# Four graph layers on one core: element offsets in the item table, flat views, registers without copies, relation sums added two items late

## The chip, the cores and the metric

The kernel runs on one core of a Trainium2 chip. The metric is the device time of one execution in microseconds, lower is better. A core has a matrix engine (PE, with its weight loads shown as PEld), a vector engine (DVE), a scalar engine (ACT), GpSimd (POOL) and a queue for transfers (SP). Each works through an instruction queue of its own, and they meet at semaphores. Instructions that a queue carries out itself (register loads, register arithmetic, waits) are written PEldq, DVEq or ACTq in the rows, and are not counted as busy time.

## The reference

A graph of 3125 nodes with 256 features and 50000 edges sorted by destination goes through four layers, each followed by a residual or a layer norm:

```
x = layernorm(x + relu(segment_sum((x @ W20[rel])[src] * weight, dst)))        # relations
x = layernorm(x + relu(x @ W + segment_sum((x @ M)[src], dst)))                # convolution
x = layernorm(x + attention(x, src, dst, edge_type_8, node_type))              # softmax over the edges of a node
x = layernorm(x + two graph convolutions with residual weights)
```

Two stages are of interest here. The relation sum adds, for each edge, a gathered row of 256 numbers to the row of its destination node. The attention adds, for each edge, a row weighted by an exponential of a score, with a running maximum per destination node.

## The kernel before, in words

The edges are sorted on the chip into cells. Pairs of 128-edge tiles are cut into 220 **items**: an item is one pair of edge tiles against one window of 128 destination nodes. A table `m.items`, built by DVE at the end of the sort stage (L514 to L522), holds four small integers for each item: its slot in the ring of gathered rows, how many pairs must have arrived, its window, and its slot in a second ring that the attention uses. What an item reads and writes depends on the data, so every engine that handles an item loads these integers into registers (`ItemRegisters.load`, L659, one TENSOR_LOAD for the fields that it asks for, always for the item after the present one). `take` (L662) then copies a register with `snap`, and the copy is used in a wait or in an address.

An address is worked out on the engine's own queue: `window(buf, t, ...)` takes row `t` of a buffer, so the queue multiplies the number by the row's width, multiplies by four bytes and adds the buffer's start; for the second half of a pair it adds one first. In the profile such a string of register arithmetic is one FUSED_REGOPS, and a copy is a MOVE unless it was drawn into the FUSED_REGOPS.

**Relation stage** (`aggregate_relations`, about 885 to 1824 us). POOL gathers rows into a ring of 16 pairs, and SP relays which pairs have arrived and releases slots once PE has multiplied them. DVE makes two one-hot matrices for an item (L1038), PE multiplies them with the two gathered tiles into one of three PSUM banks (L1014), and DVE adds the bank to the window's sum (L1046). DVE's order in an iteration is: one-hots of item i, register load, add of item i - 1, then the wide one-hots of the cells. PE waits for the one-hots, for the add of three items ago, and for the rows.

From item 13 on the same two engines also build a table of edge counts (`CellBuild`), 490 steps spread over the remaining items, 2 or 3 per item. For one step DVE makes a wide one-hot (L1271, four buffers) and, for each batch of four, narrow ones (L1265, two buffers); PE loads two registers of the step (L1073), takes them (L1076, L1079) and multiplies into one of two pairs of banks (L1173); ACT copies a finished cell out (L1207) and stores it.

The part of PE's program for an item, which the change touches:

```
slot = regs.slot(i)                          # L1009, a MOVE at L662
pe.wait_ge(onehot_ready, i + 1)
pe.wait_ge(added, i + 2)                     # L1011
pe.wait_ge(m.arrived, regs.need(i))          # a second MOVE; the wait is on a register's value
for j in (0, 1):
    mm = pe.matmul(bank(m, i % BANKS, 0, D), m.onehot[:, 2 * k + j, :], window(m.g, slot + j, 0, D), ...)
regs.load(i + 1)                             # L659
for c in cells.items(i):
    cells.tensor(pe, c)
```

**Edge stage of the attention** (`attention_edges`, about 2500 to 3440 us). A pipeline 21 items deep over all engines. PE spreads query rows to edges (L1669), spreads maxima (L1724), sums weighted rows (L1712); DVE multiplies (L1852), makes masks (L1843), reduces (L1861), weighs (L1967), adds (L1987), keeps the maxima (L1936); ACT weighs the other half (L1802). PE takes a window twice for the two halves of an item, and each take is a copy of its own.

Of the kernel before, what the change touches and what calls it, by code (L numbers as in the profile page):

```python
# [29 lines left out]
P = 128  # L30
# [201 lines left out]
def sort_and_relation_table(nc, m, a):  # L232

    with ExitStack() as ctx:
# [173 lines left out]
        def _(dve):  # L408
# [101 lines left out]
            step(nc.vector.tensor_scalar(step_f[:, :], item_f[:, 1, :], float(PAIRS - LAST_PAIRS), 2.0 * RING,  # L510
# [4 lines left out]
            step(nc.vector.tensor_copy(m.items[:, :, I_WIN], item_f[:, 0, :]))  # L515
# [6 lines left out]
            step(nc.vector.tensor_tensor(m.items[:, :, I_KV], item_f[:, 1, :], item_f[:, 0, :], ALU.subtract))  # L522
# [36 lines left out]
            step(nc.vector.tensor_scalar(m.cell_items[:, :, 0], cell_n_items[:, :], 2.0, float(CELL_BANK), ALU.mult, ALU.add))  # L559
# [45 lines left out]
I_SLOT, I_NEED, I_WIN, I_KV = range(4)  # L605
# [40 lines left out]

class ItemRegisters:
# [4 lines left out]
    def __init__(self, eng, m, stage, lo=I_SLOT, hi=I_WIN + 1):  # L652
        self.eng, self.m, self.lo, self.hi = eng, m, lo, hi
        self.sets = [[eng.alloc_register(f"{stage}_item{b}_{r}") for r in range(lo, hi)] for b in range(self.SETS)]
        self.load(0)

    def load(self, i):
        if i < ITEMS:
            self.eng.load(self.sets[i % self.SETS], self.m.items[0:1, i, self.lo:self.hi])  # L659

    def take(self, i, field, least, most):
        return self.eng.snap(self.sets[i % self.SETS][field - self.lo], min_val=least, max_val=most)  # L662

    def slot(self, i):
        return self.take(i, I_SLOT, 0, 2 * SLOTS - 2)
# [4 lines left out]
    def win(self, i):  # L670
        return self.take(i, I_WIN, 0, NT)

    def kv(self, i):
        return self.take(i, I_KV, 0, KV_RING - 1)
# [300 lines left out]
def aggregate_relations(nc, m):  # L975


    with ExitStack() as ctx:
# [6 lines left out]
        BANKS = 3  # L985
# [16 lines left out]
        def _(pe):  # L1002
# [4 lines left out]
            for i in range(ITEMS):  # L1007
# [17 lines left out]
        def _(dve):  # L1025
# [16 lines left out]
            def add(i):  # L1042
                acc = window(m.acc, regs.win(i), 0, D)
# [4 lines left out]
            for i in range(ITEMS + 1):  # L1048
# [4 lines left out]
                if i >= 1:  # L1053
                    add(i - 1)
# [6 lines left out]
class CellRegisters:  # L1061
# [4 lines left out]
    def __init__(self, eng, m):  # L1066
        self.eng, self.m = eng, m
        self.sets = [[eng.alloc_register(f"cell{b}_{r}") for r in range(2)] for b in range(self.SETS)]
        self.load(0)

    def load(self, i):
        if i < CELL_ITEMS:
            self.eng.load(self.sets[i % self.SETS], self.m.cell_items[0:1, i, 0:2])  # L1073

    def bank(self, i):
        return self.eng.snap(self.sets[i % self.SETS][0], min_val=CELL_BANK, max_val=CELL_BANK + 2)  # L1076

    def need(self, i):
        return self.eng.snap(self.sets[i % self.SETS][1], min_val=1, max_val=CELLS + 1)  # L1079
# [7 lines left out]
class CellBuild:  # L1087


    HOTS, KEPT, HALF, BATCH = 4, 3, CELL // 2, 4  # L1090
# [4 lines left out]
    def __init__(self, ctx, nc, m):  # L1095
# [17 lines left out]
        self.near = sb("near", [P, 2, self.BATCH, P], BF16)  # L1113
# [50 lines left out]
    def tensor(self, pe, i):  # L1164
# [95 lines left out]
    def vector(self, dve, i):  # L1260
        m, nc, B = self.m, self.nc, self.BATCH
        if i % B == 0:
            if i >= 2 * B:
                dve.wait_ge(self.multiplied, i - B)
            nc.vector.tensor_tensor(self.near[:, i // B % 2, :, :],  # L1265
# [277 lines left out]
def attention_edges(nc, m):  # L1543
# [20 lines left out]
    with ExitStack() as ctx:  # L1564
# [3 lines left out]
        kv = sb("kv", [P, R, 2, 2 * D])  # L1568
        dst_bc = sb("dst_bc", [P, SPREADS, 2 * P])
# [34 lines left out]
        block = ctx.enter_context(nc.Block(no_gpsimd_drain=True))  # L1604

# [53 lines left out]
        def _(pe):  # L1659
            regs = ItemRegisters(pe, m, "edge_q", I_WIN, I_WIN + 1)  # L1660
            late = ItemRegisters(pe, m, "edge_mx", I_WIN, I_WIN + 1)
            pe.wait_ge(m.q_back, 16)

            def spread_q(i):
# [51 lines left out]
            def spread_max(k):  # L1716
# [31 lines left out]
        def _(act):  # L1748
# [40 lines left out]
            def weigh(k):  # L1789
# [9 lines left out]
                for j in (0, 1):  # L1799
                    for h in (2, 3):  # L1800
                        rows = kv[:, bass.ds(slot, 1), j, D + h * DK:D + (h + 1) * DK].rearrange("p a d -> p (a d)")
# [23 lines left out]
        def _(dve):  # L1825
            regs = ItemRegisters(dve, m, "edge_k", I_NEED, I_KV + 1)
            wins = ItemRegisters(dve, m, "edge_win", I_WIN, I_WIN + 1)
# [18 lines left out]
            def multiply(i):  # L1846
# [4 lines left out]
                part = kv[:, bass.ds(regs.kv(i), 1), :, 0:D].rearrange("p a j d -> p (a j) d")  # L1851
# [64 lines left out]
            def maxima(i, part):  # L1916
# [4 lines left out]
                here, there = m.mx[:, b % 2, :, :], m.mx[:, (b + 1) % 2, :, :]  # L1921
                if step == 0 and b >= 1:
# [3 lines left out]
                    nc.vector.tensor_copy(window(here, first_window(b)), window(there, first_window(b))).then_inc(kept, 1)  # L1926
                if 1 <= step <= len(items):
                    k = items[step - 1]
                    mx = window(here, wins.win(k))
# [8 lines left out]
                if step == 9:  # L1938
                    if b >= 1:
                        dve.wait_ge(maxed, items[-1] + 1)  # L1940
                        if b >= 3:
                            dve.wait_ge(factored, b - 2)
                        nc.vector.tensor_tensor(moved[:, b % 2, :], window(there, first_window(b)),
                                                window(here, first_window(b)), ALU.subtract).then_inc(shifted, 1)
                    load_open(b + 1)

            opened = [dve.alloc_register(f"edge_open{k}") for k in (0, 1)]

            def load_open(b):
                if 1 <= b < len(batches):  # L1950
                    dve.load([opened[b % 2]], m.items[0:1, batches[b][0], I_WIN:I_WIN + 1])
# [779 lines left out]
```

## Time and profile before

| | us |
|---|---|
| median of 3 runs | 3984.95 |
| lowest and highest | 3980.77, 3995.38 |
| the profiled execution's own time | 3982.19 |
| its span, first to last instruction | 3980.4 |

The stages follow one another with a barrier between them, so the time is a sum over stages. Rows give, for an engine or a line, how often an instruction ran and how long; a wait row says which line sat idle, for what, and how long in total.

### The profile page before, as it was taken

The numbers are of one execution on the slowest core, as the hardware profiler recorded it, in microseconds if no ns is written. First come the engines' busy times: TensorE is split into PE (matmuls) and PEld (weight loads), VectorE is DVE, ScalarE is ACT, GpSimd is POOL, SyncE is SP. The second block draws the span as 40 slices with busy tenths as digits, with TensorE's granted clock in tenths as the row PEclk, the third lists the DMA queues.
The fourth block names the chain that finished last, engine by engine and source line by source line (L and its number), as shares of the span: only waits on it lengthen the run. The fifth ranks groups of instructions, "written<-read, shape, count | busy, mean of one in ns | idle before, by whom it ended". The sixth has DMA issues, their size and how long they took to land. (4 is left out here: it accounts for less than half of the span.)

```text
span 3980.4 us, 52233 instructions
## 1 busy us (share of the span) xinstructions
PE 2985.8 (75%) x11271; PEld 1894.1 (48%) x11271; DVE 2033.1 (51%) x5656; ACT 1391.0 (35%) x3675; POOL 1365.4 (34%) x1290
## 2 busy tenths in 40 slices
PE   3993222865666666666999698488888888899999
PEld 1441001332333233334555443377777777658787
DVE  9993200024555555555455344377777777571122
ACT  1330000210222222223888454265555656331211
POOL 1887777005444444422000122444444443000000
PEclk9996666987888988888999899688788878699999
DMA  4341000332333333321444677554445544126565
GB/s 137 151 154 35 24 25 29 127 115 85 108 105 103 106 103 102 105 83 30 126 130 132 195 304 308 182 155 146 148 146 160 149 144 130 52 102 203 169 214 172
DMA packets 215997, 517.19 MB, mean 130 GB/s; under 512 B 50756, under 2 KB 81894, under 8 KB 212006
## 3 DMA queue, kind: packets, MB, share of 16 engines
q0 software_dynamic: 69936, 221.12, 17.7%
q1 hardware_dynamic: 115058, 222.81, 16.8%
q10 hardware_dynamic: 30724, 70.03, 5.0%
q8 instruction: 114, 1.87, 0.2%
q14 instruction: 165, 1.35, 0.1%
HBM read 333.34 MB, written 180.49 MB: 129 GB/s over the span
## 5 line engine op out<-in xcount | busy, mean ns | idle before, releaser
L383 PE MATMUL ps<-w,xt 128*128 128x512 f32 x1000 | 481.6, 642 | 302.3 <-issue 151.6
L695 POOL DMA_INDIRECT rel_g<-table,rows_i x391 | 392.3, 1003 | 466.9 <-SPq L707 372.7
L331 POOL DMA_INDIRECT records<-rec,slots x391 | 482.5, 1234 | 201.9 <-issue 124.5
L1653 POOL DMA_INDIRECT edge_kv<-table,rows_i x391 | 375.1, 959 | 511.9 <-SPq L1629 427.2
L383 PEld LDWEIGHTS ps<-w,xt 128*128 128x128 f32 x1000 | 203.5, 208 | 563.0 <-issue 406.1
L1173 PE MATMUL ps<-cells_wide,cells_near 128*128 128x448 bf16 x980 | 310.9, 412 | 170.8 <-DVE cells_wide L1271 81.9
L1014 PE MATMUL ps<-rel_g,rel_onehot 128*128 x880 | 299.4, 472 | 141.7 <-issue 97.8
L1669 PE MATMUL ps<-acc,x 128*128 x880 | 309.7, 486 | 92.7 <-issue 61.8
L359 ACT ACTIVATE tb<-ps 128x1024 f32<-128x1024 f32 x125 | 127.9, 1025 | 633.6 <-remote 315.8
L1207 ACT ACTIVATE q<-ps 128x896 f32<-128x896 f32 x100 | 91.9, 919 | 677.2 <-PE ps L1173 527.4
L1306 PE MATMUL ps<-gcn_parts,gcn_cells 128*128 128x512 f32 x1250 | 306.0, 401 | 12.3 <-DMA gcn_cells<-cells 7.9
L1046 DVE TENSOR_TENSOR acc<-acc,ps 128x256 f32 x220 | 92.8, 422 | 417.7 <-PE ps L1014 387.5
L1014 PEld LDWEIGHTS ps<-rel_g,rel_onehot 128*128 128x128 f32 x880 | 177.6, 224 | 252.2 <-issue 233.4
L1173 PEld LDWEIGHTS ps<-cells_wide,cells_near 128*128 128x128 bf16 x980 | 100.8, 103 | 380.2 <-issue 356.0
L1306 PEld LDWEIGHTS ps<-gcn_parts,gcn_cells 128*128 128x128 f32 x1250 | 237.5, 190 | 63.6 <-issue 8.7
L1712 PE MATMUL ps<-edge_vx,edge_hots 128*128 128x261 f32 x600 | 213.2, 488 | 61.8 <-DVE edge_vx L1967 54.8
L1306 PE MATMUL ps<-conv_parts,conv_cells 128*128 128x512 f32 x625 | 245.7, 455 | 4.0 <-DMA conv_cells<-cells 4.0
L1802 ACT ACTIVATE edge_vx<-edge_kv,edge_vx 128x64 f32 x880 | 236.0, 340 | 33.0 <-ACT edge_vx L1795 1.0
L1669 PEld LDWEIGHTS ps<-acc,x 128*128 128x128 f32 x880 | 187.6, 236 | 125.0 <-issue 103.1
L1271 DVE TENSOR_SCALAR cells_wide<-cells_ids,q 128x896 bf16<-128x896 f16 x490 | 210.0, 465 | 2.1 <-PE ps L1173 1.5
L1852 DVE TENSOR_TENSOR edge_prod<-edge_kv,ps 128x512 f32<-128x512 f32 x220 | 150.8, 685 | 96.6 <-issue 58.0
L847 DVE TENSOR_SCALAR_CACHE_REDUCE acc<-ps,tile_key 128x128 f32<-128x128 f32 x391 | 131.5, 350 | 121.1 <-PE ps L836 72.3
(395 smaller groups left out, 5047.4 us busy)
## 6 DMA issues: line engine op xcount, KB each, us to landing
gcn_cells<-cells SPq DMA_DIRECT2D x250, 320.0 KB, 3.6
table<-tb SPq DMA_DIRECT2D x125, 512.0 KB
conv_cells<-cells SPq DMA_DIRECT2D x125, 320.0 KB, 2.9
cells<-q ACTq DMA_DIRECT2D x75, 448.0 KB
edge_dst_bc<-dst_rows ACTq DMA_DIRECT2D x110, 256.0 KB
cells<-q ACTq DMA_DIRECT2D x25, 256.0 KB
records<-rec,slots POOLq DMA_INDIRECT x391
rel_g<-table,rows_i POOLq DMA_INDIRECT x391
```

The source lines that it names most:

```text
L331: pool.indirect_dma_start(out=m.records, out_offset=bass.IndirectOffsetOnAxis(ap=slots[:, j:j + 1], axis=0), in_=rec[:, j, :], in_offset=N ...
L383: mm = pe.matmul(bank(m, b + h, 0, 512), xt[:, t % 2, k, :], w20[:, k, c:c + 512], start=(k == 0), stop=(k == 1))
L695: pool.indirect_dma_start(out=m.g[:, 2 * slot_of(p) + j, 0:D], out_offset=None, in_=table, in_offset=bass.IndirectOffsetOnAxis(ap=m.rows_i ...
L1014: mm = pe.matmul(bank(m, i % BANKS, 0, D), m.onehot[:, 2 * k + j, :], window(m.g, slot + j, 0, D), start=(j == 0), stop=(j == 1))
L1173: mm = pe.matmul(out, self.near[:, i // self.BATCH % 2, i % self.BATCH, :], self.wide[:, i % self.HOTS, k * HALF:(k + 1) * HALF], start=Fa ...
L1271: nc.vector.tensor_scalar(self.wide[:, i % self.HOTS, :], self.ids[:, :], self.code_of[:, i:i + 1], None, ALU.is_equal).then_inc(self.wide ...
L1306: mm = pe.matmul(bank(self.m, banks[w % len(banks)], 0, 2 * D), self.a[:, k, at * P:(at + 1) * P], self.m.parts[:, g, :], start=(g == 0), ...
L1653: pool.indirect_dma_start(out=kv[:, p % R, j, :], out_offset=None, in_=m.table8[0:ROWS * RELS8, :], in_offset=bass.IndirectOffsetOnAxis(ap ...
L1669: mm = pe.matmul(bank(m, SPREAD[i % 3], j * D, (j + 1) * D), mask(i)[:, j * P:(j + 1) * P], window(m.acc, regs.win(i) + 1, 0, D), start=Tr ...
L1712: mm = pe.matmul(bank(m, MIXED[k % 3], 0, ACCW), onehot(k)[:, j * P:(j + 1) * P], vx[:, k % 3, j, :], start=(j == 0), stop=(j == 1))
L1802: ins = nc.scalar.activation(vx[:, k % 3, j, h * DK:(h + 1) * DK], rows, ACT.Copy, scale=vx[:, k % 3, j, D + h:D + h + 1])
L1852: nc.vector.tensor_tensor(prod[:, i % 2, :, :], part, bank(m, SPREAD[i % 3], 0, 2 * D).rearrange("p (j d) -> p j d", j=2), ALU.mult).then_ ...
```

## The change

The item table gets six columns instead of four. It holds offsets in elements: the slot times 256, the window times the width of a sum's row (261), the second ring's slot times 1024, and a fifth field, the window times 4, for the table of maxima. The table of cell steps holds the bank as an offset in elements. Buffers are addressed through flat views, shifted by a constant where a half or a neighbour is meant, so that a loaded number is used without multiplying it by a row's width. Loaded registers are used as they are, without a copy; each load takes newly named registers. In the relation stage there are four PSUM banks instead of three, and DVE adds item i - 2 instead of item i - 1 after the one-hots of item i; the cell steps get eight wide buffers instead of four and three narrow ones instead of two. The table of maxima is allocated in the edge stage.

```diff
-            step(nc.vector.tensor_scalar(step_f[:, :], item_f[:, 1, :], float(PAIRS - LAST_PAIRS), 2.0 * RING,
+            step(nc.vector.tensor_scalar(item_n[:, :], item_n[:, :], float(D), None, ALU.mult))
+            step(nc.vector.tensor_scalar(step_f[:, :], item_f[:, 1, :], float(PAIRS - LAST_PAIRS), 2.0 * RING * D,
                                          ALU.is_ge, ALU.mult))
...
-            step(nc.vector.tensor_copy(m.items[:, :, I_WIN], item_f[:, 0, :]))
+            step(nc.vector.tensor_scalar(m.items[:, :, I_WIN], item_f[:, 0, :], float(ACCW), None, ALU.mult))
+            step(nc.vector.tensor_scalar(m.items[:, :, I_MAX], item_f[:, 0, :], float(HEADS), None, ALU.mult))
...
-            step(nc.vector.tensor_tensor(m.items[:, :, I_KV], item_f[:, 1, :], item_f[:, 0, :], ALU.subtract))
+            step(nc.vector.tensor_tensor(item_f[:, 0, :], item_f[:, 1, :], item_f[:, 0, :], ALU.subtract))
+            step(nc.vector.tensor_scalar(m.items[:, :, I_KV], item_f[:, 0, :], 4.0 * D, None, ALU.mult))
...
+def held(register, least, most):
+    return bass.RuntimeValue.of_register_unchecked(register).with_bounds(min_val=least, max_val=most)
+
+def flat(buf, skip=0):
+    return buf.rearrange("p a b -> p (a b)")[:, skip:]
+
+def stretch(buf, at, n):
+    return buf[:, bass.ds(at, n)]
...
     def load(self, i):
         if i < ITEMS:
+            for r in self.sets[i % self.SETS]:
+                self.eng.free_register(r)
+            self.sets[i % self.SETS] = [self.eng.alloc_register(f"{self.stage}_item{i}_{r}") for r in range(self.lo, self.hi)]
             self.eng.load(self.sets[i % self.SETS], self.m.items[0:1, i, self.lo:self.hi])
     def take(self, i, field, least, most):
-        return self.eng.snap(self.sets[i % self.SETS][field - self.lo], min_val=least, max_val=most)
+        return held(self.sets[i % self.SETS][field - self.lo], least, most)
...
-        BANKS = 3
+        BANKS, LAG = 4, 2
...
-                pe.wait_ge(added, i + 2)
+                pe.wait_ge(added, i + UNROLL + 1 - BANKS)
...
-                    mm = pe.matmul(bank(m, i % BANKS, 0, D), m.onehot[:, 2 * k + j, :], window(m.g, slot + j, 0, D),
+                    mm = pe.matmul(bank(m, i % BANKS, 0, D), m.onehot[:, 2 * k + j, :], stretch(flat(m.g, j * D), slot, D),
...
-                acc = window(m.acc, regs.win(i), 0, D)
+                acc = stretch(flat(m.acc), regs.win(i), D)
...
-                if i >= 1:
-                    add(i - 1)
+                if i >= LAG:
+                    add(i - LAG)
...
     def bank(self, i):
-        return self.eng.snap(self.sets[i % self.SETS][0], min_val=CELL_BANK, max_val=CELL_BANK + 2)
+        return held(self.sets[i % self.SETS][0], CELL_BANK * 512, (CELL_BANK + 2) * 512)
...
-    HOTS, KEPT, HALF, BATCH = 4, 3, CELL // 2, 4
+    HOTS, NEAR, KEPT, HALF, BATCH = 8, 3, 3, CELL // 2, 4
...
-            out = m.ps[:, bass.ds(at + k, 1), 0:HALF].rearrange("p a b -> p (a b)")
-            mm = pe.matmul(out, self.near[:, i // self.BATCH % 2, i % self.BATCH, :],
+            mm = pe.matmul(stretch(flat(m.ps, 512 * k), at, HALF), self.near[:, i // self.BATCH % self.NEAR, i % self.BATCH, :],
...
-                                   window(m.acc, regs.win(i) + 1, 0, D), start=True, stop=True)
+                                   stretch(flat(m.acc, ACCW), regs.win(i), D), start=True, stop=True)
...
-                                   window(m.mx[:, k // B % 2, :, :], late.win(k)), start=True, stop=True)
+                                   stretch(flat(m.mx[:, k // B % 2, :, :]), late.peak(k), HEADS), start=True, stop=True)
...
-                part = kv[:, bass.ds(regs.kv(i), 1), :, 0:D].rearrange("p a j d -> p (a j) d")
+                part = stretch(rings, regs.kv(i), 4 * D).rearrange("p (j d) -> p j d", j=2)[:, :, 0:D]
```

The other places that use an item's registers (L1798, L1929, L1964, L1974) are rewritten in the same way.

## Rows read from the trace of the kernel before

**Rows 1.** The page's first part: busy time of each engine, share, instructions.

```profile
span 3980.4 us, 52233 instructions
PE 2985.8 (75%) x11271; PEld 1894.1 (48%) x11271; DVE 2033.1 (51%) x5656; ACT 1391.0 (35%) x3675; POOL 1365.4 (34%) x1290
```

**Rows 2.** Windows: relation stage, edge stage; busy us of each engine, PEclk, DMA.

```profile
core 0: us, PE busy (x) PEld busy (x) DVE busy (x) ACT busy (x) POOL busy (x), PEclk, DMA share, GB/s
970.00:1810.00 840.00, 565.64 (x1766) 259.30 (x1765) 443.62 (x1206) 178.62 (x194) 334.90 (x334) 0.87 0.31 100
2600.00:3350.00 750.00, 656.33 (x3048) 553.24 (x3049) 560.15 (x1591) 445.54 (x1559) 319.33 (x333) 0.81 0.51 150
```

**Rows 3.** Waits, 970 to 1810 us: who waited, us in total, times, longest.

```profile
DVE acc L1046 <- PE ps L1014: 375.0, 188, 6.2
POOL rel_g L695 <- SPq L707: 362.3, 81, 11.8
...
PE ps L1173 <- DVE cells_wide L1271: 80.5, 120, 1.6
...
PE ps L1014 <- DVE rel_onehot L1038: 21.8, 41, 0.7
```

**Rows 4.** Timeline of PE, three cell steps and the next item.

```profile
1302.04 0.55 PE L1173 MATMUL ps<-cells_wide,cells_near 128*128 128x448 bf16 x2 [0.23 <-issue]
1303.09 0.55 PE L1173 MATMUL ps<-cells_wide,cells_near 128*128 128x448 bf16 x2 [0.51 <-DVE cells_wide L1271]
1304.11 0.55 PE L1173 MATMUL ps<-cells_wide,cells_near 128*128 128x448 bf16 x2 [0.46 <-issue]
1305.26 1.13 PE L1014 MATMUL ps<-rel_g,rel_onehot 128*128 x4 [0.61 <-issue]
```

**Rows 5.** PE's queue by line, 970 to 1810 us: count, ns minimum/median/maximum.

```profile
L659 PEldq TENSOR_LOAD <-items x202: 747/752/1635, 974.9 to 1806.7; - x101
...
L662 PEldq MOVE  x404: 4/29/29, 974.6 to 1806.3; - x135
...
L1073 PEldq TENSOR_LOAD <-cell_items x479: 13/518/1482, 973.2 to 1809.4; - x160
...
L1076 PEldq MOVE  x478: 15/29/29, 975.7 to 1809.0; - x160
...
L1079 PEldq MOVE  x479: 29/29/700, 970.3 to 1809.1; - x160
...
L1011 PEldq EVENT_SEMAPHORE  x202: 13/51/51, 974.6 to 1806.2; - x101
...
L1169 PEldq EVENT_SEMAPHORE  x119: 51/51/51, 980.5 to 1805.1; - x119
```

**Rows 6.** Address arithmetic around one cell step (from 1303) and one item.

```profile
L1173 PEldq FUSED_REGOPS  x3: 46/46/60, 1303.0 to 1304.0; - x3
...
L1014 PEldq FUSED_REGOPS  x2: 46/53/60, 1305.2 to 1305.3; - x2
```

**Rows 7.** Windows at a granted clock of 0.50: two in the relation stage, one in the edge stage.

```profile
1125.90:1132.60 6.70, 6.17 (x14) 2.94 (x15) 2.23 (x7) 0.72 (x1) 0.08 (x1) 0.50 0.15 48
...
1501.30:1508.10 6.80, 6.42 (x16) 2.36 (x14) 4.44 (x12) 1.14 (x2) 1.34 (x2) 0.50 0.02 5
...
3003.20:3016.70 13.50, 13.50 (x46) 11.79 (x46) 7.70 (x21) 6.29 (x22) 3.79 (x4) 0.50 0.38 116
```

**Rows 8.** Waits of DVE, 2600 to 3350 us.

```profile
DVE edge_prod L1852 <- issue: 29.3, 78, 0.8
DVE edge_vx L1967 <- issue: 21.2, 52, 1.0
DVE acc L1987 <- issue: 20.9, 41, 1.5
```

**Rows 9.** Line 662, the takes, 2600 to 3350 us: copies and addresses.

```profile
L662 DVEq MOVE  x750: 3/36/687, 2600.1 to 3349.8; - x188
L662 PEldq FUSED_REGOPS  x748: 58/63/68, 2600.4 to 3349.6; - x187
```

**Rows 10.** Windows of 100 us in the edge stage, L1669 alone: its matmuls, PEclk.

```profile
2800.00:2900.00 100.00, 34.83 (x99) 21.00 (x98) 0.77 0.50 149
2900.00:3000.00 100.00, 33.48 (x103) 20.32 (x103) 0.86 0.51 153
```

**Rows 11.** Sort stage: the longest wait from 530 to 870 us, and one step of the item table.

```profile
DVE cell_by L543 <- PE ps L400: 314.0, 1, 314.0
...
L521 DVE TENSOR_TENSOR least<-least x8: 375/375/387, 496.5 to 516.8; 1x220 f32<-1x220 f32 x8
```

More of the change, by code:

```diff
@@ L652, in __init__ @@
     def __init__(self, eng, m, stage, lo=I_SLOT, hi=I_WIN + 1):
-        self.eng, self.m, self.lo, self.hi = eng, m, lo, hi
-        self.sets = [[eng.alloc_register(f"{stage}_item{b}_{r}") for r in range(lo, hi)] for b in range(self.SETS)]
+        self.eng, self.m, self.stage, self.lo, self.hi = eng, m, stage, lo, hi
+        self.sets = [[] for b in range(self.SETS)]
         self.load(0)
@@ L670, in win, with peak @@
     def win(self, i):
[L671 removed]
+        return self.take(i, I_WIN, 0, NT * ACCW)
     def kv(self, i):
[L674 removed]
+        return self.take(i, I_KV, 0, (KV_RING - 1) * 4 * D)
+    def peak(self, i):
+        return self.take(i, I_MAX, 0, NT * HEADS)
     def free(self):
@@ L1067, in __init__ @@
         self.eng, self.m = eng, m
-        self.sets = [[eng.alloc_register(f"cell{b}_{r}") for r in range(2)] for b in range(self.SETS)]
+        self.sets = [[] for b in range(self.SETS)]
         self.load(0)
@@ L1072, in load @@
         if i < CELL_ITEMS:
+            for r in self.sets[i % self.SETS]:
+                self.eng.free_register(r)
+            self.sets[i % self.SETS] = [self.eng.alloc_register(f"cell{i}_{r}") for r in range(2)]
             self.eng.load(self.sets[i % self.SETS], self.m.cell_items[0:1, i, 0:2])
     def bank(self, i):
-        return self.eng.snap(self.sets[i % self.SETS][0], min_val=CELL_BANK, max_val=CELL_BANK + 2)
+        return held(self.sets[i % self.SETS][0], CELL_BANK * 512, (CELL_BANK + 2) * 512)
     def need(self, i):
-        return self.eng.snap(self.sets[i % self.SETS][1], min_val=1, max_val=CELLS + 1)
+        return held(self.sets[i % self.SETS][1], 1, CELLS + 1)
     def free(self):
@@ L1800, in weigh @@
                     for h in (2, 3):
-                        rows = kv[:, bass.ds(slot, 1), j, D + h * DK:D + (h + 1) * DK].rearrange("p a d -> p (a d)")
+                        rows = stretch(rings[:, (2 * j + 1) * D + h * DK:], slot, DK)
                         ins = nc.scalar.activation(vx[:, k % 3, j, h * DK:(h + 1) * DK], rows, ACT.Copy,
@@ L1925, in maxima @@
                         dve.wait_ge(max_spread, batches[b - 2][-1] + 1)
-                    nc.vector.tensor_copy(window(here, first_window(b)), window(there, first_window(b))).then_inc(kept, 1)
+                    nc.vector.tensor_copy(stretch(here, first_window(b), HEADS),
+                                          stretch(there, first_window(b), HEADS)).then_inc(kept, 1)
                 if 1 <= step <= len(items):
                     k = items[step - 1]
-                    mx = window(here, wins.win(k))
+                    mx = stretch(here, wins.peak(k), HEADS)
                     if step == 1:
@@ L1942, in maxima @@
                             dve.wait_ge(factored, b - 2)
[L1943 to L1947, printed above, removed]
+                        nc.vector.tensor_tensor(moved[:, b % 2, :], stretch(there, first_window(b), HEADS),
+                                                stretch(here, first_window(b), HEADS), ALU.subtract).then_inc(shifted, 1)
+                        load_open(b + 1)
+            opened = {}
             def load_open(b):
                 if 1 <= b < len(batches):
-                    dve.load([opened[b % 2]], m.items[0:1, batches[b][0], I_WIN:I_WIN + 1])
+                    if b >= 3:
+                        dve.free_register(opened.pop(b - 2))
+                    opened[b] = dve.alloc_register(f"edge_open{b}")
+                    dve.load([opened[b]], m.items[0:1, batches[b][0], I_MAX:I_MAX + 1])
             def first_window(b):
-                return dve.snap(opened[b % 2], min_val=0, max_val=NT)
+                return held(opened[b], 0, NT * HEADS)
             def differences(k):
@@ L1963, in weigh @@
             def weigh(k):
-                part = kv[:, bass.ds(rows.kv(k), 1), :, D:D + 2 * DK].rearrange("p a j d -> p (a j) d")
+                part = stretch(rings, rows.kv(k), 4 * D).rearrange("p (j d) -> p j d", j=2)[:, :, D:D + 2 * DK]
                 dve.wait_ge(exp_ready, k + 1)
@@ L1973, in add @@
                 b = k // B
-                acc = window(m.acc, into.win(k))
+                acc = stretch(flat(m.acc), into.win(k), ACCW)
                 dve.wait_ge(summed, k + 1)
@@ L2018, in _ @@
                 maxima(i, 4)
-            for r in opened:
+            for r in opened.values():
                 dve.free_register(r)
```

27 lines of the change are left out of this document (14 added, 13 removed).

## The prediction

> **What bounds the kernel now.** The page comes first: PE is busy for 75% of the span, DVE for half, ACT and POOL for a third [rows 1]. As the stages stand one after another, each was then read by itself. The windows separate two unlike stages [rows 2]. In 840 us of the relation stage PE is busy for 566 us, DVE for 444, POOL for 335: no engine's work fills the stage. In 750 us of the edge stage PE is busy for 656 us, at a mean granted clock of 0.81.
>
> So what holds the relation stage? The list of waits [rows 3] says that DVE waits 375 us for PE and POOL 362 us for slots to come free; both are behind PE. PE itself is recorded as waiting for one-hots of DVE, 80.5 us for the wide ones and 21.8 us for an item's. The timeline puts a doubt on that reading [rows 4]: of two successive cell steps the one is put down as 0.51 us idle for DVE, the other as 0.46 us idle with nothing to wait for, and the matmuls start 1.05 and 1.02 us apart, whichever name stands behind. A wait that is as long as no wait is no wait. What fills the idle time shows in PE's own queue, which issues one thing after another [rows 5, 6]. A cell step is a register load (518 ns), two MOVEs (29 each), two strings of address arithmetic (46 and 60) and two matmuls. The five control instructions sum to 518 + 58 + 46 + 60 = 682 ns. The step's pitch in the timeline is 1.02 us; the remaining 0.34 us over seven issued things is 48 ns of gap each. So the queue, not a semaphore, accounts for the pitch.
>
> The same count over the stage: 840 us / 202 items is 4.16 us an item, with 479 / 202 = 2.37 cell steps in each. Medians give 752 (the item's load) + 2.37 x 518 + 215 (its two MOVEs, one wait of 51 and two strings, 46 and 60) + 2.37 x 164 (MOVEs and strings of a cell step) + 30 (one wait of 51 for 119 of 479 steps) = 2614 ns. The remaining 1.54 us over 25.2 issued things is 61 ns each, stretched loads (up to 1.6 us) among them. I take 54 ns of gap, the middle of 48 and 61. A MOVE that goes is then worth 29 + 54 = 83 ns of PE's queue and a wait that comes 51 + 54 = 105 ns.
>
> **The change part by part: relation stage.** *Copies and multiplications.* An item loses two MOVEs (166 ns), and each of its two strings loses the multiplication by the row's width. That a string one operation longer takes 60 instead of 46 ns [rows 6] prices an operation at 14 ns, so 28 ns for both. That is 194 ns an item. A cell step loses the same, 194 ns.
>
> *Waits.* The MOVEs carried waits: an item's its one-hots, a cell step's its wide one-hot. Those waits must go elsewhere. No row shows the new placement, so it is bounded: if each wait needs an instruction of its own, each item and step gets 105 ns back, and the saving is 89 ns x (220 + 490) = 63 us; if none does, 194 x 710 = 138 us. I take the placement in which one wait instruction holds two semaphores: the item's existing one (L1011) takes the one-hots with it, and of the cell steps the quarter that has one already (L1169, 119 of 479 [rows 5]) needs no other, three quarters get one. Then an item saves 194 ns and a cell step 194 - 0.75 x 105 = 115 ns: 220 x 0.194 + 490 x 0.115 = 42.7 + 56.4 = 99 us. With a gap of 48 ns it would be 93, with 61 ns 107. The loads of 752 and 518 ns stay.
>
> *The clock.* At a granted clock of 0.50 PE is busy for 6.17 of 6.70 us and 6.42 of 6.80 us [rows 7], so there at most 6 to 8% can be had, not the 11% that 99 us are of the 220 x 4.16 = 915 us of the items. A mean clock of 0.87 [rows 2] is a share at half speed of 2 x (1 - 0.87) = 26%. Four per cent less over 26% of 915 us is 10 to 11 us: **88 us** are left.
>
> *Banks, late addition, more buffers.* These move waits: PE for the addition, PE for the wide one-hots, DVE for its buffers. By the reading above PE doesn't stand at any of them, so they are worth nothing; if the recorded waits are real, they are worth up to 80.5 + 21.8 = 102 us in the window, which is a rival. Adding two items late can delay nothing on POOL: SP releases a slot once it is multiplied, not once it is added. Behind the later addition on DVE's queue stand the next wide one-hots; DVE has 375 us of waiting to give [rows 3]. The one more iteration at the end costs one item's one-hots and an addition, 1 or 2 us at most.
>
> **Edge stage.** *DVE.* A MOVE of 36 ns goes ahead of each use of a register [rows 9], 90 ns with its gap. It counts only where DVE stands for its own queue: the idle times with nothing to wait for, 29.3 us in 78 at L1852, 21.2 in 52 at L1967, 20.9 in 41 at L1987, together 71.4 us in 171 [rows 8]. 171 x 0.09 = 15.4 us in 750, 18 us over all 220 items (187 items are in the window, 748 strings at four each [rows 9]). *PE.* Its takes are strings, 63 ns; four an item become two when the same register serves both halves, 2 x 117 ns x 220 = 51 us of queue time. At half clock none of this counts, since PE is busy for all of 13.50 us [rows 7]. That is 2 x (1 - 0.81) = 38% of the stage. The bounds are 0 and 18 + 51 = 69 us. I take DVE's 18 us over the 62% at full clock, **11 us**, and nothing for PE: with 656 of 750 us busy it is nearer to a full engine than to a waiting queue.
>
> **Elsewhere.** DVE gets three more steps on the item table, of the kind at L521 (375 ns [rows 11]); with about 1 us for the chain from one to the next, 4 us. They are covered: DVE afterwards waits 314 us for PE at L543. Without that cover they would cost those 4 us. ACT's strings in the edge stage lose a multiplication; ACT is busy for 446 of 750 us [rows 2] and no wait above names it.
>
> **Sum.** 3982.2 (the profiled execution's own time) - 88 - 11 = **3883 us**. The median of the runs, 3985, stands 3 us above the profiled execution; the forecast is not moved for that. What is late next in the relation stage is the register loads, which become two thirds of PE's control time; at half clock it is PE's array.
>
> **The rivals.**
>
> *B: the recorded waits are real.* Then eight wide buffers, three narrow ones, a fourth bank and the late addition free 102 us on top, and the time is 3883 - 102 = 3781 us. For it: 120 idle times of PE are put down to DVE's wide one-hots. Against it: the equal pitch [rows 4], and that DVE itself stands 375 us.
>
> *C: the queue works ahead and hides its control work.* Then PE's pitch is set by something else, and shortening the queue gives nothing: 3982 us. The rows speak against it in the relation stage: a matmul of 0.55 us is over before the next starts [rows 4], and PE is idle for 274 of 840 us. In the edge stage, where PE is idle for only 94 of 750 us, they bear it out for PE. The Trainium skill, "Advanced Engine Details and Errata", section "Sequencer Loop", states that other engine instructions can be read and queued while a control instruction executes in microcode; taken to mean that control work costs the engine nothing, it would give no change in either stage. The trace agrees where PE has matmuls in stock, the edge stage, and not where each matmul follows its own register work.
>
> *D: part of it only.* The queue is held by the loads, whose stretched cases (752 to 1635, 518 to 1482 ns) absorb time saved ahead of them, or each wait gets its own instruction and the clock falls a little: 20 to 60 us less, 3922 to 3962 us. For it: the 13 ns between 48 and 61 ns of gap, which are not all gap.
>
> *E, slower: the clock.* A PE kept busier may be granted less. In two windows of the edge stage L1669 runs 103 matmuls at a clock of 0.86 and 99 at 0.77 [rows 10], 4% for 0.09. A fall from 0.81 to 0.50 over the whole stage would cost 14% of its 880 us (220 items at 750 / 187), about 125 us, and end at 3883 + 125 = 4008 us. It decides against the 99 us once the stage loses 11%, that is below a clock of about 0.56. Against it: of the two windows the one with more matmuls has the higher clock, and in the relation stage more work per microsecond has only 26% of the time to lose from.
>
> **How the numbers follow.** The forecast's mechanism with 60 to 145 us saved has 0.72, B 0.10, C 0.08, D 0.07, E 0.03. The time is that of the first, 3883 us. The bounds of the wait placement (63 to 138 us, less the clock) and of the edge stage (0 to 69 us) reach 3825 and 3930 us; with a part of D that holds 8 in 10: **3825 to 3935**. Half a per cent, some 20 us, is about what a measurement of this kernel can tell from no change. Faster by more than that are the first, B and D, 0.89; the same is C, 0.08; slower is E, 0.03.
>
> **What the changed profile would show.** On PE's queue no MOVE at L1076, L1079 or L662; strings one operation shorter (46 and 32 ns); a wait instruction at every cell step, not every fourth; loads unchanged at 752 and 518 ns. Cell steps some 0.91 us apart instead of 1.02, items 3.7 us instead of 4.16, the relation stage 80 to 95 us shorter. POOL waiting less for slots, and DVE less for PE by about as much as the stage is shorter. PE's idle time at L1173 and L1014 shrinks for both names, DVE and issue, alike; if it shrinks for DVE alone and by its full 80 us, B is right. In the edge stage half as many strings for PE at the takes, no MOVE on DVE, and 5 to 20 us less; 40 us or more would say that PE's strings were in the way. The forecast is wrong if the loads lengthen when they come closer together, if more wait instructions appear than I placed, or if the clock in either stage moves by more than 0.03.

## The result, and the profile after

The changed kernel takes 3828.4 us (median of 10 runs, 3813.5 to 3849.8) against 3984.2 us before: ratio 0.9612, 95% interval 0.9588 to 0.9637, 156 us less. The forecast was 99 us less, 3883 us. Its range, 3825 to 3935, holds the time with 3 us to spare.

The profiled execution took 3861.2 us, longer than any of the ten runs; why becomes plain with a second profile (below). The page's first part, against [rows 1]:

```profile
span 3859.4 us, 49564 instructions
PE 2926.0 (76%) x11271; PEld 1872.6 (49%) x11271; DVE 2024.8 (52%) x5659; ACT 1382.1 (36%) x3675; POOL 1366.4 (35%) x1290
```

The engines' work is the same within three instructions; 2669 fewer instructions are counted in all. Windows of 740 us in both stages, against [rows 2]:

```profile
core 0: us, PE busy (x) PEld busy (x) DVE busy (x) ACT busy (x) POOL busy (x), PEclk, DMA share, GB/s
970.00:1710.00 740.00, 502.93 (x1754) 236.52 (x1754) 443.40 (x1200) 178.28 (x194) 334.82 (x334) 0.97 0.35 113
2500.00:3240.00 740.00, 666.90 (x3093) 561.11 (x3092) 556.24 (x1607) 447.54 (x1588) 325.13 (x336) 0.82 0.52 155
```

The relation stage does in 740 us nearly what took 840 (1754 of 1766 matmuls, the same gather work of POOL), and its mean granted clock rose from 0.87 to 0.97. PE is busy for less time there, since more of its matmuls run at the full clock.

What PE's queue issues for an item and a cell step (count, ns minimum/median/maximum), against [rows 5, 6]:

```profile
L680 PEldq TENSOR_LOAD <-items x201: 701/752/1644, 974.8 to 1708.2; - x101
...
L1100 PEldq TENSOR_LOAD <-cell_items x476: 8/518/1420, 970.4 to 1709.4; - x159
...
L1197 PEldq EVENT_SEMAPHORE  x475: 5/51/51, 970.4 to 1709.0; - x159
...
L1036 PEldq EVENT_SEMAPHORE  x201: 3/51/51, 974.6 to 1707.9; - x101
...
L1199 PEldq FUSED_REGOPS  x2: 42/44/46, 1303.6 to 1303.7; - x2
```

No MOVE is left. Each cell step has a wait instruction (L1197, 475 for 476 loads; before it was one in four), an item still has one. The loads cost what they did. The strings are 42 and 46 ns instead of 46 and 60. In the timeline of PE the cell steps start 0.93 us apart instead of 1.02 [rows 4]:

```profile
1302.78 0.55 PE L1199 MATMUL ps<-cells_wide,cells_near 128*128 128x448 bf16 x2 [0.98 <-DVE cells_wide L1297]
1303.71 0.55 PE L1199 MATMUL ps<-cells_wide,cells_near 128*128 128x448 bf16 x2 [0.38 <-issue]
1304.64 0.58 PE L1038 MATMUL ps<-rel_g,rel_onehot 128*128 x1 [0.38 <-issue]
```

The waits of the relation stage, against [rows 3]:

```profile
POOL rel_g L719 <- SPq L731: 270.8, 80, 6.9
DVE acc L1070 <- PE ps L1038: 270.0, 178, 3.6
...
PE ps L1199 <- DVE cells_wide L1297: 69.2, 130, 1.3
...
PE ps L1038 <- DVE rel_onehot L1062: 15.9, 35, 1.1
```

DVE and POOL each wait some 90 to 105 us less, the time by which the stage is shorter. The idle time that is put down to wide one-hots is still there, 69.2 us, with twice as many buffers for them. At the two lines together PE's idle time shrank under both names, from 102 to 85 us for DVE and from 161 to 140 us with nothing to wait for ("issue").

The stages by the first and last start of a line's matmuls. Items of the relation stage, before and after:

```profile
L1014 PE MATMUL ps<-rel_g,rel_onehot x880: 379/379/791, 912.2 to 1819.7; 128*128 x176
```

```profile
L1038 PE MATMUL ps<-rel_g,rel_onehot x880: 379/379/791, 913.7 to 1719.8; 128*128 x176
```

907.5 us became 806.1, 101 us less. In the edge stage the same line for the spread of query rows, before (L1669) and after (L1698):

```profile
L1669 PE MATMUL ps<-acc,x x880: 377/380/791, 2514.4 to 3381.7; 128*128 x176
```

```profile
L1698 PE MATMUL ps<-acc,x x880: 377/380/792, 2413.8 to 3265.0; 128*128 x176
```

867.3 us became 851.2, only 16 us less. The spans of the two profiles differ by 121 us, and not by the 156 us of the runs.

### The profile page after: what moved, and what is told of

It reads as the page before. It is cut to its first block and busy times, and to the rows that moved or that the text cites. A ratio compares the mean times of both kernels' runs of the same rounds, so it can differ in the third digit from the quotient of the medians.

```text
span 3859.4 us, 49564 instructions
## 1 busy us (share of the span) xinstructions
PE 2926.0 (76%) x11271; PEld 1872.6 (49%) x11271; DVE 2024.8 (52%) x5659; ACT 1382.1 (36%) x3675; POOL 1366.4 (35%) x1290
## 5 line engine op out<-in xcount | busy, mean ns | idle before, releaser
L1199 PE MATMUL ps<-cells_wide,cells_near 128*128 128x448 bf16 x980 | 277.5, 368 | 157.9 <-issue 74.3
L1698 PE MATMUL ps<-acc,x 128*128 x880 | 304.2, 479 | 85.7 <-issue 59.8
L1038 PE MATMUL ps<-rel_g,rel_onehot 128*128 x880 | 264.6, 427 | 114.9 <-issue 80.5
L1332 PE MATMUL ps<-gcn_parts,gcn_cells 128*128 128x512 f32 x1250 | 306.3, 401 | 12.4 <-ACT gcn_parts L1502 8.0
L1038 PEld LDWEIGHTS ps<-rel_g,rel_onehot 128*128 128x128 f32 x880 | 160.5, 202 | 204.0 <-issue 189.2
L1698 PEld LDWEIGHTS ps<-acc,x 128*128 128x128 f32 x880 | 184.1, 231 | 117.3 <-issue 96.6
L1741 PE MATMUL ps<-edge_vx,edge_hots 128*128 128x261 f32 x600 | 201.4, 466 | 47.3 <-DVE edge_vx L2000 28.4
```

What stands on the lines that cost most here:

```text
L1199: mm = pe.matmul(stretch(flat(m.ps, 512 * k), at, HALF), self.near[:, i // self.BATCH % self.NEAR, i % self.BATCH, :], self.wide[:, i % se ...
L1332: mm = pe.matmul(bank(self.m, banks[w % len(banks)], 0, 2 * D), self.a[:, k, at * P:(at + 1) * P], self.m.parts[:, g, :], start=(g == 0), ...
L1741: mm = pe.matmul(bank(m, MIXED[k % 3], 0, ACCW), onehot(k)[:, j * P:(j + 1) * P], vx[:, k % 3, j, :], start=(j == 0), stop=(j == 1))
```

## The experiments

Theory: PE's own queue sets the relation stage, and the copies that are gone are the gain. Rivals: the recorded waits for DVE are real and the deeper buffers free them; the queue works ahead; and, new with this profile, the higher granted clock is what made the stage shorter.

**The changed kernel again**, for a second profile (no edit).

> The changed kernel once more, for a second profile. The runs of it stand 156 us below those of the kernel before, its first profiled execution only 121 us, with the relation stage 101 us shorter at a granted clock of 0.94 instead of 0.85 and the edge stage 22 us shorter at an unchanged 0.78. If the missing 35 us are chance in the clock of one execution, this profile has a span near 3825 us, and the edge stage, where the clock is lowest, is the one that is shorter than 943 us while the relation stage stays within 10 us of 837. If the high clock of the relation stage was chance, it falls back to about 0.86 here and that stage takes 850 to 870 us.

3826.5 us, span 3816.2. Its line for the edge stage and its windows, over the relation stage and over the edge stage's items:

```profile
L1698 PE MATMUL ps<-acc,x x880: 377/379/791, 2415.0 to 3228.7; 128*128 x176
```

```profile
970.00:1710.00 740.00, 504.51 (x1750) 237.22 (x1749) 440.71 (x1195) 176.42 (x192) 335.07 (x334) 0.96 0.35 113
...
2415.00:3229.00 814.00, 715.04 (x3397) 598.52 (x3397) 616.29 (x1775) 491.59 (x1729) 355.71 (x369) 0.83 0.52 154
```

The relation stage is within 2 us of the first profile, and its clock is high again. The edge stage is 813.7 instead of 851.2 us: there the first profile lacked its 35 us. The same window of the first profile has a clock of 0.80:

```profile
2414.00:3265.00 851.00, 748.59 (x3395) 626.25 (x3396) 619.38 (x1774) 490.95 (x1727) 355.76 (x369) 0.80 0.50 148
```

PE's busy time differs by 33.6 us for the same 3396 matmuls. One profile can't size this stage; runs must.

**Only the registers and addresses.**

```diff
-        BANKS, LAG = 4, 2
+        BANKS, LAG = 3, 1
...
-    HOTS, NEAR, KEPT, HALF, BATCH = 8, 3, 3, CELL // 2, 4
+    HOTS, NEAR, KEPT, HALF, BATCH = 4, 2, 3, CELL // 2, 4
```

> The changed kernel with three banks, addition one item late, four wide buffers and two narrow ones, as before; offsets, flat views and registers without copies stay. If PE's own queue sets the relation stage, this is the whole change: within 10 us of the changed kernel, ratio 0.958 to 0.965. If the recorded waits for one-hots and buffers were real, 100 us of the gain are lost: ratio 0.98 to 0.99.

3828.0 us, ratio to the kernel before 0.9619 (0.9583 to 0.9654), against 0.9624 for the changed kernel in the same set of runs: the whole change.

**Only the banks, buffers and the late addition** (the kernel before, with these edits alone).

```diff
-        BANKS = 3
+        BANKS, LAG = 4, 2
...
-    HOTS, KEPT, HALF, BATCH = 4, 3, CELL // 2, 4
+    HOTS, NEAR, KEPT, HALF, BATCH = 8, 3, 3, CELL // 2, 4
...
-                if i >= 1:
-                    add(i - 1)
+                if i >= LAG:
+                    add(i - LAG)
```

> The kernel before with four banks, addition two items late, eight wide buffers and three narrow ones, and nothing else of the change. If PE's own queue sets the relation stage: no change, ratio 0.997 to 1.003, the idle time of PE that is put down to DVE's wide one-hots still 60 to 100 us. If the recorded waits were real: 80 to 100 us less, ratio 0.975 to 0.98. If deeper buffers are what raised the granted clock: the relation stage at 0.94 here and 20 to 25 us shorter.

3982.2 us, ratio 0.9996 (0.9976 to 1.0015). The wait and the window of this kernel:

```profile
PE ps L1173 <- DVE cells_wide L1271: 70.0, 114, 1.5
```

```profile
970.00:1810.00 840.00, 569.71 (x1764) 260.33 (x1764) 442.59 (x1205) 176.50 (x192) 336.85 (x338) 0.86 0.31 100
```

Twice the buffers leave most of the recorded wait (80.5 us before), the time and the clock where they were. The wait was for the most part PE's own queue under another name; the two experiments together rule the first rival out.

**The change without its edge stage.** The edge stage of the kernel before, on two further columns with numbers of rows.

```diff
-I_SLOT, I_NEED, I_WIN, I_KV, I_MAX = range(5)
+I_SLOT, I_WIN, I_NEED, O_WIN, O_KV = range(5)
...
-            regs = ItemRegisters(pe, m, "edge_q", I_WIN, I_WIN + 1)
+            regs = IndexRegisters(pe, m, "edge_q", O_WIN, O_WIN + 1)
```

> The changed kernel with the edge stage as before: its registers hold numbers of rows, are copied at each take and multiplied in the queues. What it loses against the changed kernel is the edge stage's part. By the sum on record 11 us (ratio to the kernel before 0.964), by the first profile 22 us (0.967); if the 35 us that the first profile lacks belong to the edge stage, 45 to 60 us (0.973 to 0.976).

3884.6 us, ratio 0.9769 (0.9733 to 0.9806). The relation stage's part is thus 98 us, the edge stage's 58 us, each to within some 15 us by this interval.

**PE's part of the edge stage as before; DVE's copies there as before.** The first gives PE numbers of windows again (`window(m.acc, regs.win(i) + 1, 0, D)`); the second reuses and copies the registers of DVE's four loads:

```diff
+        self.copied = stage in ("edge_k", "edge_win", "edge_w", "edge_acc")
...
+        return self.eng.snap(register, min_val=least, max_val=most) if self.copied else held(register, least, most)
```

> The changed kernel with PE's two takes in the edge stage as before: numbers of windows, copied and multiplied anew for each half; DVE and ACT keep the offsets. The edge part of the change is worth 58 us (3884.6 with the whole edge stage old, 3826.5 with it new). If PE's strings were in the way there, against the sum on record, most of that is lost: 3865 to 3885. If DVE's copies were, as the sum had it, nearly nothing is: 3825 to 3840.

> The changed kernel with registers reused and copied at each take on DVE in the edge stage alone; offsets, flat views and PE's half stay as changed. By the sum on record, which counted one copy of 90 ns where DVE is seen to stand for its own queue, at full clock only: 11 us, 3837. If DVE's queue is what most of the edge stage waits for, all four copies of an item count: PE's strings gave back 18 of the 58 us, so 30 to 40 us here, 3857 to 3867.

3844.6 us (0.9633 to 0.967 of before) and 3873.4 us (0.9711 to 0.9748). DVE's copies are worth some 47 us, clear of the changed kernel's own interval (0.9588 to 0.9637). PE's strings come out at 18 us by the medians, but their interval overlaps that one, so that they are worth anything isn't shown. The windows over the items of the edge stage say the same: before, with PE's part as before, and with DVE's copies back:

```profile
2514.00:3382.00 868.00, 739.49 (x3396) 618.26 (x3396) 631.76 (x1777) 498.40 (x1731) 353.53 (x369) 0.80 0.49 145
```

```profile
2415.00:3235.00 820.00, 721.84 (x3396) 604.97 (x3396) 616.16 (x1774) 491.33 (x1728) 356.73 (x368) 0.83 0.52 153
```

```profile
2411.00:3270.00 859.00, 741.78 (x3396) 620.35 (x3396) 627.15 (x1775) 495.31 (x1729) 352.92 (x370) 0.80 0.50 147
```

PE's idle time there, the window less PE's busy time, is 128.5 us before and 102.4 and 99.0 us in the two profiles of the changed kernel. With PE's part as before it stays at 98.2 us; with DVE's copies back it is 117.2 us. Waits of PE at the sum of the weighed rows: before, after, and with DVE's copies back:

```profile
PE ps L1712 <- DVE edge_vx L1967: 54.4, 33, 2.4
...
PE ps L1712 <- issue: 8.2, 5, 2.0
```

```profile
PE ps L1741 <- DVE edge_vx L2000: 23.9, 23, 2.0
PE ps L1741 <- issue: 19.1, 15, 1.8
```

```profile
PE ps L1746 <- DVE edge_vx L2005: 45.7, 25, 2.9
PE ps L1746 <- issue: 12.8, 7, 2.6
```

DVE's queue time reaches PE: PE stands for the rows that DVE weighs, and this wait halves when the copies go and returns with them. Part of it only changes its name: under both names together the line stands idle for 62.6, 43.0 and 58.5 us.

Idle time is not the whole gain. From the profile before to the second profile after, the stage's 54 us are 29.5 us of PE's idle time and 24.5 us of its busy time, at a clock of 0.83 instead of 0.80. In the first profile after, with the clock still at 0.80, the stage gained 16 us. The clock of a whole execution is 0.872 to 0.876 in the five runs with DVE's copies back and 0.876 to 0.887 in those of the changed kernel, so it goes with the copies; no run held it while they went, and how much of the 47 us comes through it stays open.

**One register more for a cell step; fewer for an item; copies back on PE.**

```diff
-            self.eng.load(self.sets[i % self.SETS], self.m.cell_items[0:1, i, 0:2])
+            self.eng.load(self.sets[i % self.SETS], flat(self.m.cell_items)[0:1, 2 * i:2 * i + (3 if i < CELL_ITEMS - 1 else 2)])
```

> The changed kernel with three registers loaded for each cell step instead of two; the third is not used. The item's load of three registers takes 234 ns more than the cell's load of two. If PE's own queue sets the relation stage, 490 x 0.234 = 115 us are added: 3940. If the queue works ahead and hides its loads: no change, 3826. On the clock: if PE's granted clock falls where PE stands idle behind its queue, the relation stage's clock goes back from 0.94 to 0.90 or less and the stage takes more than 115 us longer; if it falls because PE is busy, the clock rises above 0.94.

3945.6 us, 119 more; the item matmuls run from 911.8 to 1825.7 us, 108 more, at a clock of 0.86:

```profile
912.00:1826.00 914.00, 609.94 (x1881) 286.64 (x1882) 477.75 (x1293) 184.60 (x204) 370.27 (x370) 0.86 0.30 98
```

```diff
-I_SLOT, I_NEED, I_WIN, I_KV, I_MAX = range(5)
+I_SLOT, I_NEED, I_KV, I_WIN, I_MAX = range(5)
...
-            regs = ItemRegisters(pe, m, "rel")
+            regs = ItemRegisters(pe, m, "rel", I_SLOT, I_NEED + 1)
...
-            regs = ItemRegisters(dve, m, "rel")
+            regs = ItemRegisters(dve, m, "rel", I_WIN, I_WIN + 1)
```

> The changed kernel with its item table's columns in another order, so that an engine loads only the fields that it uses: PE in the relation stage two instead of three, DVE there one instead of three, DVE's first load in the edge stage two instead of three. If PE's own queue sets the relation stage, 220 x 0.234 = 51 us go there and the stage's clock rises a little further; the edge stage gives 0 to 51 us (its load is DVE's). Sum: 3725 to 3775, ratio 0.935 to 0.948. If loads are hidden: 3826, no change.

3737.2 us, ratio 0.9365 (0.9342 to 0.9387), 89 us below the changed kernel. PE's and DVE's loads in the relation stage:

```profile
L680 PEldq TENSOR_LOAD <-items x200: 124/519/1127, 974.8 to 1648.8; - x100
L680 DVEq TENSOR_LOAD <-items x200: 281/287/1146, 975.1 to 1646.2; - x100
...
L1038 PE MATMUL ps<-rel_g,rel_onehot x880: 379/379/791, 913.3 to 1662.5; 128*128 x176
```

The relation stage's items take 749.2 us, 57 less; most of the other 32 us lie in the edge stage, where DVE's first load is narrower too. With one, two and three registers at 287, 518 and 752 ns, each further one costs some 233 ns.

Then the copies come back, on PE and in the relation stage alone, for an item's registers and for both of a cell step. One of the lines:

```diff
-        return held(self.sets[i % self.SETS][0], CELL_BANK * 512, (CELL_BANK + 2) * 512)
+        return self.eng.snap(self.sets[i % self.SETS][0], min_val=CELL_BANK * 512, max_val=(CELL_BANK + 2) * 512)
```

> The changed kernel with registers reused and copied at each take on PE in the relation stage alone, offsets and flat views kept. If a copy costs 83 ns of PE's queue: an item gets 2 x 83 = 166 ns back; a cell step 166 less the wait instruction of 105 on three steps of four, which its copy then carries again, 87 ns. 220 x 0.166 + 490 x 0.087 = 79 us: 3905, so that the multiplications alone are worth 20 us. If the copies were free and the multiplications were what counted: 3826 to 3835.

3916.4 us, 90 more. Its items:

```profile
L1044 PE MATMUL ps<-rel_g,rel_onehot x880: 379/379/791, 914.4 to 1809.5; 128*128 x176
```

895.1 us, 89 more than in the changed kernel and 12 less than before. So the copies are some 90 us of the relation stage's gain, and the shorter strings, with DVE's own copies there, some 12.

**A matmul more in the kernel before.** Does the clock make the stage shorter?

```diff
-        mm.then_inc(self.multiplied, 1)
+        pe.matmul(m.ps[:, 3, 0:self.HALF], self.near[:, i // self.BATCH % 2, i % self.BATCH, :],
+                  self.wide[:, i % self.HOTS, 0:self.HALF], start=True, stop=True, skip_group_check=True).then_inc(self.multiplied, 1)
```

> The kernel before with one matmul more at each cell step, of the step's own operands into a bank that nothing reads; it leaves nothing of the computation out. PE's queue gets one more thing to issue, 30 to 90 ns a step, 15 to 45 us in all, and PE's idle time behind the queue is filled by some 0.2 us of work a step. If the granted clock of the relation stage falls because PE stands idle behind its queue, it rises here from 0.85 to 0.92 or more, with the queue no shorter than before, and the stage takes 930 to 970 us (938 before). If the clock falls because PE is busy, it goes below 0.85 and the stage takes 970 us or more. If the clock follows the shorter queue and not the idle time, it stays at 0.85.

3990.7 us, ratio 1.000 (0.998 to 1.002). Its items and its window:

```profile
L1014 PE MATMUL ps<-rel_g,rel_onehot x880: 379/379/789, 915.3 to 1824.5; 128*128 x176
```

```profile
970.00:1810.00 840.00, 586.40 (x2237) 263.96 (x2237) 444.44 (x1203) 176.50 (x192) 334.46 (x335) 0.99 0.30 100
```

The clock rose from 0.87 to 0.99, as PE's idle time was filled, and the items took 909.2 us, not 907.5. The clock follows the idle time and, in this stage, gives no time back: the queue sets the pace at either clock. The added matmul could have cost queue time that the higher clock then gave back, but the pitch of PE's register loads (L1073 in the kernel before) excludes that. Between two cell steps of one item it is 1.05 us where the clock is 1.0 throughout (the median of 197) and 1.04 us where it is 0.50 throughout (65); with the added matmul at full clock it is 1.05 us (277). One fall of the clock shows in the timeline of the kernel before, ahead of the half-clock window at 1125.90 of [rows 7]:

```profile
1121.90 0.55 PE L1173 MATMUL ps<-cells_wide,cells_near 128*128 128x448 bf16 x2 [0.51 <-DVE cells_wide L1271]
1123.02 1.13 PE L1014 MATMUL ps<-rel_g,rel_onehot 128*128 x4 [0.57 <-issue]
1124.33 0.55 PE L1173 MATMUL ps<-cells_wide,cells_near 128*128 128x448 bf16 x2 [0.18 <-issue]
1126.00 0.92 PE L1173 MATMUL ps<-cells_wide,cells_near 128*128 128x448 bf16 x2 [1.13 <-DVE cells_wide L1271]
```

PE stood idle for 0.51, 0.57, 0.18 and 1.13 us before these four groups; the last pair of matmuls takes 0.92 instead of 0.55 us.

**Still fewer loads**, on the kernel with narrow loads: DVE keeps a ring offset for 22 items instead of loading it again; then also one register instead of two for a cell step.

```diff
-            regs = ItemRegisters(dve, m, "edge_k", I_NEED, I_KV + 1)
+            regs = ItemRegisters(dve, m, "edge_k", I_NEED, I_KV + 1, 22)
...
-                rows.load(k + 1)
```

> The kernel with narrow loads (3737 us), in which DVE keeps an item's ring offset for 22 items in the edge stage, so that the load of one register ahead of the weighing is gone: 285 ns and a gap of about 50 an item, 220 x 0.335 = 74 us of DVE's queue. If DVE's queue holds the edge stage as much as the change itself showed (40 us for four copies and their gaps, some 75 us of queue): 35 to 45 us less, about 3697. If PE's array alone is what is left there: 3730 to 3737. The relation stage is the same, 779 us.

```diff
-            self.eng.load(self.sets[i % self.SETS], self.m.cell_items[0:1, i, 0:2])
+            self.eng.load(self.sets[i % self.SETS], self.m.cell_items[0:1, i, 1:2])
...
-        return held(self.sets[i % self.SETS][0], CELL_BANK * 512, (CELL_BANK + 2) * 512)
+        return ((self.need(i) + 1) & 1) * 1024 + CELL_BANK * 512
```

> The same, and PE in the relation stage loads one register instead of two for a cell step; the bank is worked out from the number of the cell in two more register operations. If PE's own queue sets the relation stage, a step saves 234 ns and pays for two operations, 80 to 100 ns each with their gaps: 35 to 75 ns, 490 x that = 17 to 37 us less than without it. If the operations cost as much as a load: no change.

3730.1 and 3724.5 us, ratios 0.936 (0.934 to 0.938) and 0.936 (0.9339 to 0.9381): neither can be told from the 0.9365 of the kernel with narrow loads. The gains of 35 to 45 us and of 17 to 37 us that a holding queue would have given did not come; each expectation named no change as its other outcome. PE's wait for the weighed rows in the edge stage, with narrow loads and with the offset kept:

```profile
PE ps L1741 <- DVE edge_vx L2000: 26.1, 27, 1.9
```

```profile
PE ps L1742 <- DVE edge_vx L2000: 19.6, 19, 1.9
```

DVE's shorter queue takes 6.5 us off this wait and no more than 7 us off the time. Over the items of that stage PE's idle time falls from 94 to 81 us in these two profiles, while its busy time grows from 697 to 714 us and its clock goes from 0.86 to 0.83; what holds that stage instead wasn't settled. In the second, the load fell to 287 ns, but the cell steps of its timeline still start 0.91 us apart (1300.94 and 1301.85, against 0.93): the two register operations cost about what the register did.

## Why the prediction was right, and where not

**What bounds the stage: right.** That the recorded waits on DVE were for the most part the queue's own time, read from two pitches of 1.05 and 1.02 us [rows 4], is shown by the two halves of the change (0.9619 and 0.9996) and by the added register (119 us for 115). One count was off: the 25.2 issued things an item take two matmuls for an item, where [rows 4] shows four. With 27.2 the gap is 57 ns instead of 61, nearer to the 54 that were used.

**The sum for the relation stage: 99 us before the clock, measured 98.** The wait instructions came out as placed: one at every cell step, the item's taking two semaphores. That the total fits so well is in part luck, as two terms missed in opposite directions. A pair of strings lost 4 and 14 ns, not 14 each, and the multiplications gave some 12 us instead of 20. The copies, less the new waits, gave some 90 us, where the prediction's prices make 220 x 0.166 + 490 x 0.087 = 79.

**The clock term, minus 11 us: wrong.** It took the share at half clock, 26%, as given, and assumed that a gain is lost there. (Its own factors, 4% of 26% of 915 us, make 9.5 us.) The share fell with the queue, since the clock falls where PE stands idle, and the matmul added to the kernel before shows that this stage's time doesn't follow the clock. The Trainium skill, "TensorE: Matmul & The Clock Gate", section "Part 1: The HAM clock gate", says that "the default state is throttled, and activity releases the throttle"; the clock of 0.99 under added work agrees. Rival E, a clock that falls because PE is kept busier, had the sign the wrong way round in this stage. A clock that moves by more than 0.03 was one of the prediction's signs of being wrong; here it moved by 0.10.

**The edge stage, 11 us: mis-sized, measured 58.** The step that failed is DVE's term: its copies were counted only where DVE itself is recorded as idle behind its queue. They gave some 47 us, as DVE's queue time also delays what PE waits for; the row for it, 54.4 us of PE behind L1967, stood in the trace before. "Nothing for PE" may be right: 18 us by the medians, within the noise, and no change in PE's idle time. The sign "40 us or more would say that PE's strings were in the way" therefore pointed at the wrong engine. The share at half clock was taken as given here too; the stage's clock was 0.80 before and 0.80 and 0.83 after, and which part of the 58 us came through it isn't shown.

**The range held by 3 us.** Its lower end, 3825, is not what its bounds add up to: their tops, 138 and 69 us less 11 for the clock, make 196 us, or 3786. That the time lies inside says little about the edge stage's term.

**The rivals.** B is excluded by the two halves of the change, and C in the relation stage by the added register. In the edge stage, where the prediction granted C for PE, the run with PE's part as before doesn't contradict it. On C's ground the Trainium skill, "Advanced Engine Details and Errata", section "Sequencer Loop", says that other engine instructions can be read and queued while a control instruction executes; the added matmul, which left the stage's time as it was, agrees for the engine's work. The control work itself is not hidden in the relation stage, as the added register shows. D's lengthening loads didn't appear (752 and 518 ns as before).

**The sort stage.** That the added steps are hidden, as forecast, fits DVE's wait for PE there: 306.3 us instead of 314.0, so that the wait took them up.

Of the 57 us by which the forecast missed, 47 lie in the edge stage and 10 to 11 in the clock term.

## What to carry to other kernels

Before believing a wait in a list, compare the pitch of a step that has it with one that hasn't: equal pitches pointed here to the engine's own queue as the bound, and one register more in each load, with the queue's count beside it, settled it. Loaded registers that are never rewritten need no copies, and an engine should load only the fields that it uses. When an engine's queue is shortened, look also at the rows in which others wait for that engine: its own recorded idle time understates what it holds up.

## What the runs showed of the hardware

A register more in a load costs about 233 ns of the queue, in a cell step as in an item (287, 518 and 752 ns for one, two and three). A copy of 29 ns takes 88 ns of PE's queue from its start to the next instruction's (median in the relation stage before). A matmul more at each of 490 steps cost the stage 2 us, and raised its granted clock from 0.87 to 0.99. The edge stage of one and the same kernel took 814 us at a clock of 0.83 and 851 us at 0.80, in two executions.
